# Splitting the attention's weight fold into two-part products and spreading its preparation over the first feed-forward

## What was changed

- The fold's operands are split into high parts (ScalarE, `part_high`) and low parts (GpSimd, `part_low`), and each float32 product becomes three fp32r products. The two products with one column for the biases become one row of 258 columns with the query bias as a broadcast stationary operand; VectorE turns the row into a column with the identity (`diag`). Parts of `wk`, `wq` and `wv` lie in buffers of the first phase that are free by then.
- GpSimd's additions of the repeats stand in chunks 3 to 6 of its loop, instead of behind it. The loads of `wq` and `proj` come later, since the raw down weights share their memory.
- In the first chunk TensorE's first gate product stands before the router products, all six hidden blocks before the loop, and the split of the down weights comes right after the first `gate_up` on VectorE.
- In all chunks the transposed token weights stand between the second gate and up products, and `normalise` before the first `weigh`.
- In the attention one addition of 257 columns makes the values and the shift.

```diff
+            else:
+                for c in range(2, CHUNKS):
+                    prep.rstd_of(pool, c)
+                    prep.token_weights(pool, c - 1, wb_made)
+                    if c == 3:
+                        pool.wait_ge(att_in, 16 * 9)
...
+                        add_head_group(0, 0)
+                    elif c == 4:
+                        add_head_group(0, 1)
+                        add_head_group(0, 2)
+                    elif c == 5:
+                        add_head_group(1, 0)
+                        add_biases()
+                    elif c == 6:
+                        add_head_group(1, 1)
+                        add_head_group(1, 2)
             prep.token_weights(pool, CHUNKS - 1, wb_made)
             if load is not None:
-                pool.wait_ge(att_in, 16 * 9)
-                for i, total in enumerate((load["attn"]["wq"][0], load["attn"]["proj"][0])):
-                    flat = total.rearrange("p g d -> p (g d)")
-                    pool.wait_ge(rep_in[i], 16 * (R - 1))
-                    for r in range(R - 1):
-                        nc.gpsimd.tensor_tensor(flat, flat, repeats[r], ALU.add).then_inc(folded, 1)
...
+                for n in ("proj", "wv", "bv", "bq", "wk", "wq"):
+                    fold.part_low(pool, n)
                 after.rstd_of(pool, 0)
...
+                if last and fold is not None:
+                    fold.part_high(act, "wv", [(att_in, 16 * 9), (up_made, FB * (CHUNKS - 1))])
+                    fold.part_high(act, "bv", [])
+                    fold.part_high(act, "bq", [(bq_folded, R - 1)])
+                    fold.part_high(act, "wk", [(wk_ready, 2), (dn_made, CT * (CHUNKS - 1))])
+                    fold.part_high(act, "wq", [(folded, R - 1)])
                 silu(c, 2)
...
-                weigh(c, 0)
                 if not first and not last:
                     prep.normalise(dve, c + 1)
                 elif first and not opened:
                     prep.xt_low(dve, c + 1, 1 - par, 0, misc_ps)
+                weigh(c, 0)
...
                 gate_up(0, 0)
+                weight_low(UP_READY)
             chunk(0, 0, True, False)
...
                 if not made:
                     gate(c, par, fb)
+                if fb == 1:
+                    weight(c, par)
+                if not made:
                     up(c, par, fb)
-                if fb == 0:
-                    weight(c, par)
...
-                pe.wait_ge(wlow, GATE_READY)
+                product(gate_ps[0], slice(0, P), 0, {
+                    0: [(whigh, GATE_READY), (prep.xt_hi_done, KD)], KD: [(prep.xt_lo_done, KD)],
+                    2 * KD: [(wlow, GATE_READY)]}).then_inc(gate_made, 1)
                 prep.logits(pe, 0, 0, misc_ps)
-                gate(0, 0, 0)
...
+    def part_high(self, act, n, arrived):
+        for summed_or_loaded in arrived:
+            act.wait_ge(*summed_or_loaded)
+        hi = self.parts[n][0]
+        self.nc.scalar.activation(hi[:, :, :], self.raw(n), ACT.Copy).then_inc(self.part_hi[n], 1)
+
+    def part_low(self, pool, n):
+        hi, lo = self.parts[n]
+        pool.wait_ge(self.part_hi[n], 1)
+        self.nc.gpsimd.tensor_tensor(lo[:, :, :], self.raw(n), as_f32(hi[:, :, :]), ALU.subtract).then_inc(self.part_lo[n], 1)
...
-        for m, d in enumerate(blocks):
-            group(ybias_ps[:, m:m + 1], [(wk[:, g, d], bq[:, 0, g:g + 1]) for g in gs])
-        group(cbias_ps, [(bq[:, 0, g:g + 1].broadcast_to([P, P]), wk[:, g, D:D + 1]) for g in gs])
+        group(row_ps, pairs("bq", "wk", lambda x, g: x[:, g, :].broadcast_to([P, P]))).then_inc(self.row_made, 1)
...
-            last = group(a_ps[m], [(wq[:, g, d], wk[:, g, :]) for g in gs])
+            last = group(a_ps[m], pairs("wq", "wk", lambda x, g: x[:, g, d]))
...
-            last = group(b_ps[m], [(wv[:, g, d], proj[:, g, :]) for g in gs])
+            last = group(b_ps[m], pairs("wv", "proj", lambda x, g: x[:, g, d]))
...
-                nc.vector.tensor_tensor(shift[:, t:t + 1], v_ps[:, D:D + 1], v_bias[:, D:D + 1],
-                                        ALU.add).then_inc(shift_done, 1)
-                nc.vector.tensor_tensor(v_f[:, t % 2, :], v_ps[:, 0:D], v_bias[:, 0:D], ALU.add).then_inc(v_f_done, 1)
+                nc.vector.tensor_tensor(v_f[:, t % 2, 0:D + 1], v_ps[:, 0:D + 1], v_bias[:, :],
+                                        ALU.add).then_inc(v_f_done, 1)
```

More of the change, by code:

```diff
@@ L314, in moe_phase @@
             raw_gu = sb("raw_gu", [P, KD, 2 * F])
-            raw_dn = sb("raw_dn", [P, FB, D])
+            raw_dn = fold.aw["raw_dn"]
+            fold.parts_in((h_hi, h_lo), (xt_hi, xt_lo))
             raw_rt = sb("raw_rt", [P, KD, E])
@@ L332, in moe_phase @@
             parts.append((dn_in, raw_dn[:, :, :], w["dn_hi"][:, :, :], w["dn_lo"][:, :, :]))
-            GATE_READY, UP_READY, DN_READY = 1 + KD, 1 + 2 * KD, 2 + 2 * KD
+            GATE_READY, UP_READY = 1 + KD, 1 + 2 * KD
         if load is not None or store is not None:
@@ L346, in _ @@
                         sp.dma_start(consts[n][:, :], load[n]).then_inc(att_in, 16)
-                    for n in ("wq", "wk", "wv", "proj", "bq", "bk", "bv"):
+                    for n in ("wk", "wv", "bq", "bk", "bv", "wq", "proj"):
+                        if n == "wq":
+                            sp.wait_ge(wlow, UP_READY + 1)
                         sp.dma_start(load["attn"][n][0], load["attn"][n][1]).then_inc(att_in, 16)
@@ L373, in _, with add_head_group @@
                 prep.token_weights(pool, 0, None)
-            with pool.Fori(2, CHUNKS) as c:
-                prep.rstd_of(pool, c)
-                prep.token_weights(pool, c - 1, wb_made)
+            def add_head_group(i, r):
+                total = load["attn"][("wq", "proj")[i]][0]
+                flat = total.rearrange("p g d -> p (g d)")
+                n = i * (R - 1) + r
+                pool.wait_ge(rep_in[i], 16 * (R - 1))
+                need(pool, folded, n)
+                nc.gpsimd.tensor_tensor(flat, flat, repeats[r], ALU.add).then_inc(folded, 1)
@@ new lines, in add_biases @@
+            def add_biases():
+                bq = load["attn"]["bq"][0]
+                for r in range(1, R):
+                    need(pool, bq_folded, r - 1)
+                    nc.gpsimd.tensor_tensor(bq[:, 0, :], bq[:, 0, :], bq[:, r, :], ALU.add).then_inc(bq_folded, 1)
+            if load is None:
+                with pool.Fori(2, CHUNKS) as c:
+                    prep.rstd_of(pool, c)
+                    prep.token_weights(pool, c - 1, wb_made)
+            else:
+                for c in range(2, CHUNKS):
+                    prep.rstd_of(pool, c)
+                    prep.token_weights(pool, c - 1, wb_made)
+                    if c == 3:
+                        pool.wait_ge(att_in, 16 * 9)
+                        nc.gpsimd.tensor_copy(fold.aw["wk"][:, :, D], load["attn"]["bk"][0]).then_inc(wk_ready, 1)
+                        nc.gpsimd.memset(fold.aw["wk"][:, :, D + 1], 0.0).then_inc(wk_ready, 1)
+                        add_head_group(0, 0)
[8 more added lines that the diff above has]
+                        add_head_group(1, 2)
@@ L423, in chunk @@
             def chunk(c, par, last, first=False):
[L424 to L432, removed]
+                silu(c, 0)
+                if first:
+                    prep.xt_high(act, c + 1, 1 - par, 0, misc_ps)
+                silu(c, 1)
+                hi(c, par, 0)
+                if first:
+                    prep.xt_high(act, c + 1, 1 - par, 1, misc_ps)
+                hi(c, par, 1)
                 if not last and not first:
@@ L455, in _ @@
                     weight_high(n)
+                silu(0, 0)
                 prep.logits_out(act, 0, misc_ps)
-                silu(0, 0)
+                weight_high(UP_READY)
                 prep.pair_weights(act, 0)
@@ L460, in _ @@
                 prep.xt_high(act, 1, 1, 0, early_ps)
+                silu(0, 2)
                 hi(0, 0, 0)
@@ L463, in _ @@
                 hi(0, 0, 1)
-                weight_high(UP_READY)
-            chunk(0, 0, False, first=True)
+                silu(0, 3)
+                prep.logits_out(act, 1, misc_ps)
+                hi(0, 0, 2)
+                hi(0, 0, 3)
+                silu(0, 4)
+                prep.pair_weights(act, 1)
+                hi(0, 0, 4)
+                silu(0, 5)
+                hi(0, 0, 5)
+            else:
+                chunk(0, 0, False, first=True)
             with act.Fori(0, (CHUNKS - 2) // 2) as j:
@@ L468, in _ @@
                 chunk(2 * j + 2, 0, False)
+            if fold is not None:
+                fold.part_high(act, "proj", [(folded, 2 * (R - 1))])
             chunk(CHUNKS - 1, 1, True)
@@ L530, in chunk @@
                         prep.xt_low(dve, c + 1, 1 - par, k // (CT // KD), misc_ps)
+                if opened:
+                    gate_up(c, 2)
+                    weigh(c, 2)
```

(131 more changed lines are left out.)

3 lines of the change are left out of this document (1 added, 2 removed).

## The program it belongs to

```python
x = x + 0.5 * moe(layernorm(x))    # 8 experts of 96 features, top 2
x = x + attn(layernorm(x))
x = x + 0.5 * moe(layernorm(x))

# attn: 16 query heads of 128, 4 groups of keys and values, tiled 4 times to 16
Q = x @ WQ.T + bQ
K = tile(x @ WK.T + bK); V = tile(x @ WV.T + bV)
scores = Q K^T over all 16 * 128 features, causal
Z = (softmax(scores) / sqrt(128)) @ V
return Z @ proj
```

## The kernel as it stood

| What | Value |
| --- | --- |
| Time, median of 3 runs | 673.46 us (672.76 to 676.8) |
| Time of the profiled execution | 674.17 us |
| Span in its profile | 672.3 us |
| TensorE busy | 648.9 us (97%) |
| VectorE busy | 452.7 us (67%) |
| ScalarE busy | 238.7 us (36%) |
| GpSimd busy | 110.7 us (16%) |
| Granted TensorE clock, mean | 0.997 |

### Profiler output for the unedited kernel

How to read it: one execution, slowest core, us unless ns; L and a number is a source line. 1 busy time by engine, 2 the same in 40 slices (tenths; PEclk the granted TensorE clock), 3 DMA queues, 4 the chain that set the end, 5 groups by cost and what they waited for, 6 DMA issues and landing times. The chain is left out here.

```text
span 672.3 us, 11426 instructions
## 1 busy us (share of the span) xinstructions
PE 648.9 (97%) x4032; PEld 561.0 (83%) x4032; DVE 452.7 (67%) x1294; ACT 238.7 (36%) x513; POOL 110.7 (16%) x187
## 2 busy tenths in 40 slices
PE   3999999999998998999999999999999999999998
PEld 2787878878787897899999998887888878889787
DVE  5876676766757455876876867757676666766553
ACT  3433242332423233534444444444233332333321
POOL 2111010110105402322231312101010010101100
PEclk9999999999999989999999999999999999999999
DMA  7470000000002000000000000000000000000001
GB/s 240 157 223 2 1 0 0 0 0 0 0 0 73 24 0 1 1 1 1 1 1 1 1 1 1 1 1 1 32 1 32 0 31 31 0 32 0 31 1 64
DMA packets 16455, 16.66 MB, mean 25 GB/s; under 512 B 1696, under 2 KB 15904, under 8 KB 16416
## 3 DMA queue, kind: packets, MB, share of 16 engines
q1 hardware_dynamic: 14640, 13.78, 6.4%
q10 hardware_dynamic: 1776, 2.38, 1.0%
HBM read 11.96 MB, written 4.19 MB: 24 GB/s over the span
## 5 line engine op out<-in xcount | busy, mean ns | idle before, releaser
L260 PE MATMUL s<-xt_hi,gu_hi 128*128 128x512 f32 x384 | 124.3, 405 | 0.0
L489 DVE TENSOR_TENSOR moe_gu<-moe_sg,s 128x512 f32<-128x512 f32 x96 | 65.7, 685 | 87.0 <-PE s L260 47.4
L260 PE MATMUL s<-xt_lo,gu_hi 128*128 128x512 f32 x384 | 121.0, 396 | 0.0
L260 PE MATMUL s<-xt_hi,gu_lo 128*128 128x512 f32 x384 | 120.5, 395 | 0.0
L421 ACT ACTIVATE moe_h_hi<-moe_hid 128x512 fp32r<-128x512 f32 x96 | 60.7, 632 | 159.7 <-DVE moe_hid L495 158.9
L614 PE MATMUL q<-dn_hi,moe_h_hi 128*128 128x256 f32 x384 | 109.6, 285 | 1.4 <-DVE moe_h_lo L500 1.2
L614 PE MATMUL q<-dn_hi,moe_h_lo 128*128 128x256 f32 x384 | 107.2, 279 | 0.0
L614 PE MATMUL q<-dn_lo,moe_h_hi 128*128 128x256 f32 x384 | 107.2, 279 | 0.0
L260 PEld LDWEIGHTS s<-xt_lo,gu_hi 128*128 128x128 f32 x384 | 72.3, 188 | 17.6
L260 PEld LDWEIGHTS s<-xt_hi,gu_lo 128*128 128x128 f32 x384 | 72.1, 188 | 17.6
L260 PEld LDWEIGHTS s<-xt_hi,gu_hi 128*128 128x128 f32 x384 | 68.6, 189 | 15.4 <-ACT lg_t L158 0.3
(11 more groups left out here) (162 smaller groups left out, 1070.4 us busy)
## 6 DMA issues: line engine op xcount, KB each, us to landing
x<-in_x SPq DMA_DIRECT2D x8, 512.0 KB, 3.5
out<-x SPq DMA_DIRECT2D x7, 512.0 KB, 2.9
moe_raw_gu<-in_wq SPq DMA_DIRECT2D x3, 512.0 KB, 7.6
moe_raw_gu<-in_proj SPq DMA_DIRECT2D x3, 512.0 KB, 5.0
moe_raw_gu<-in_w_gate ACTq DMA_DIRECT2D x2, 384.0 KB, 5.0
moe_raw_gu<-in_w_up ACTq DMA_DIRECT2D x2, 384.0 KB, 6.3
moe_raw_dn<-in_w_down ACTq DMA_DIRECT2D x1, 768.0 KB, 9.3
wq<-in_wq SPq DMA_DIRECT2D x1, 512.0 KB, 3.9
```

The lines of the kernel that those rows point to most:

```text
L260: last = self.nc.tensor.matmul(out, self.w[a][:, k, block_of], b[:, par, k, :], start=i == 0, stop=i == len(terms) - 1)
L489: nc.vector.tensor_tensor(gu[:, fb % 2, :], sg[:, fb % 2, :], up_ps[fb % 2], ALU.mult).then_inc(gu_done, 1)
```

## On the chip

Run time went down by 1.1%.

The changed kernel takes 666.65 us (median of 4 runs, 666.45 to 667.42) beside 673.3 us (median of 4, 672.76 to 676.8) for the kernel before. The ratio is 0.9893, with an interval of 0.9858 to 0.9927. That is 6.65 us, where 8.6 were forecast, and inside the predicted range of 660.5 to 669.5.

The account below looks back on a forecast made before the run. TensorE was taken to bound the kernel nearly everywhere (busy 648.9 of 672.3 us); minus 4.4, 1.2, 2.2, 0.8 and nothing for the attention sum to minus 8.6 us, 664.9; predicted 665 us, range 660.5 to 669.5.

Parts of the forecast that it names:

- the fold: Products before the transposes of the normalised rows: 72 split products replace 32 float32 ones, 8.6 us instead of 13.0, minus 4.4.
- The opening: First chunk: first gate product fills most of 1.7 us before router products; down weights' split costs VectorE; minus 0.8 us net.
- the token weights: Transposed token weights stand one product later (1.4 us), so most of their 2.5 us of TensorE waiting goes: minus 2.2 us.
- The additions on GpSimd: Head-group additions move from the last chunk into earlier ones and stay hidden; the down products' wait goes: minus 1.2 us.
- The forecast way to a slower kernel: Ten large GpSimd operations each hold VectorE 2.2 us with TensorE waiting: 22 us more, about 687 us; slower chance 0.05.
- The attention: In the attention one VectorE operation of 0.15 us per step goes, beside a busy TensorE: worth nothing.
- all else: Outside fold and attention: GpSimd additions minus 1.2 us, token weights' waiting minus 2.2, first chunk minus 0.8 net.

## Looking back

### Why the prediction was right in sum and where its terms were off

**The main cause is the fold.** The stretch from the first product of the attention's weights to the transposes behind it shrank from 13.02 to 8.41 us, 4.6 of the 6.65 us gained. The forecast for it was 4.4 us, from 13.0 to 8.6: 8.0 us for the 72 products, stretched to 8.6 us by the normalised rows from VectorE, for which the transposes wait. It came out the other way round. The products took 8.41 us (0.117 us each, and not 0.11), and the rows were there 8.21 us after the fold began, 0.2 us ahead of their use. The two errors nearly cancel, so that the term came this close is in part luck.

**The reason given for that term was only half of it.** The prediction counted products: 32 float32 ones against 72 split ones of 0.11 us. With the split alone taken back (float32 products, but without the one-column ones) the fold took 10.41 us and the kernel 668.33 us. So the split is worth 2.0 us, and getting rid of the 12 one-column bias products 2.6 us, more than the split. Put back alone, in place of the row's twelve split products, they made the fold 2.74 us longer (11.15 us, and 669.71 us for the kernel). Of these, 1.5 to 1.7 us is not their own time: behind them the granted clock, the share of its full clock at which TensorE may run, was 0.66 in the stretch from 235 to 240 us, and products that start 0.12 us apart at 2.4 GHz started 0.22 us apart at 1.2 GHz. The windows of the kernel before had shown the same, 0.77 and 0.89 in the two stretches of 5 us from 235 us on, 1.00 in those beside them. The prediction did not read that column, and got the sum right since a measured 13.02 us includes the slow stretch.

**The opening was mis-sized.** The forecast was that the first chunk gains 0.8 us, and that 2.2 of the 2.5 us for which TensorE waited for the token weights go, 1.4 us of them at the end of the first chunk: 2.2 us up to the second chunk. The waits for the token weights are indeed gone, all 2.5 us (1.4, 0.6 and 0.5 us in three chunks). But in the profiles the kernel was 0.47 us behind at the router products of the second chunk, 2.7 us short of the forecast. Three things, 2.6 us in all, took it:
- The rearrangement made new waits of TensorE: 0.8 us ahead of the first gate product, which now waits for ScalarE's copy of the transposed tokens, 0.4 us for a silu, and 0.4 us ahead of the first down products. Waits up to there, with one of 0.15 us that stayed, fell from 3.07 to 1.77 us, by 1.3 and not by 2.2.
- TensorE starts at half pace (0.43 us for a product of 512 columns, later 0.23), and the moment at which it doubles differs between executions: four executions of this same opening doubled at 14.9, 17.4, 18.0 and 18.1 us, the kernel before at about 15.8. The profile after had 14 slow products, that of before 8; 6 times 0.2 is 1.2 us. The new order alone doesn't do this: it also rose at 14.9 us, and the old order, put back alone, gave 666.94 us beside 666.65, and was 0.5 us behind the new one where both had about 7 slow products. That the order has no share in it isn't shown. The granted-clock column shows 1.00 in these stretches, so here the level is read from the pace. The Trainium skill, TensorE: Matmul & The Clock Gate, What's actually happening, says that the same kernel has 6, 11 or 14 slow matmuls depending on the clock gate's phase at its start; the traces here agree, with about 7, 12, 14 and 14.
- Two smaller ones: the first transposes began 0.2 us later (9.31 and 9.11 us), and the 72 down products of the first chunk took 9.46 us from the first start to the last, where it had been 9.18. No wait shows why, and the cause of both stays open.

**The additions on GpSimd: the mechanism was right, the size was a third.** Spread over the chunks, the six additions make TensorE wait nowhere, though they still hold VectorE's subtractions of two SBUF operands, as here (GpSimd's two additions end at 99.07 us, and the subtraction takes 1.63 us instead of 0.69):

```profile
93.82 5.25 POOL L383 TENSOR_TENSOR wq_proj<-wq_proj,moe_raw_gu 128x1024 f32<-128x1024 f32 x2
...
98.00 1.63 DVE L542 TENSOR_TENSOR moe_h_lo<-moe_hid,moe_h_hi 128x512 fp32r<-128x512 f32 x1
```

The lead over the kernel before shrinks by 0.2 us over those five chunks, where the down products of a chunk take 9.26 to 9.31 us from first start to last instead of 9.18; why isn't known. But one of the new subtractions, the low part of `proj`, took the place of the additions in the last chunk: during its 2.39 us from 210.32 us on, VectorE's subtraction of two SBUF operands took 1.91 us instead of 0.69, and the down products waited 0.8 us where it had been 1.2. So 0.4 us came of the 1.2, and 0.6 us more from the token weights' wait in the same chunk, which the move of the weights removed. That this subtraction is the cause is read from the overlap; moving it was not tried. The Trainium skill, GPSIMD Engine Reference, Key points, says that GpSimd shares its SBUF interfaces with VectorE, and that VectorE's instructions with two SBUF inputs contend for them; the trace agrees, since VectorE's multiplication with one operand in PSUM, at 210.75 us in the same overlap, took its usual 0.69 us. The forecast way to a slower kernel was ten such collisions of 2.2 us each, with TensorE waiting. VectorE was held four times, by 0.1 to 1.2 us, and TensorE waited in one of them, 0.8 us.

**The attention was wrong.** Dropping an operation of 0.15 us per tile was put at nothing because TensorE is busy there. With the two additions put back the kernel took 666.86 us beside 666.65, a difference within the scatter; but the attention's 31 steps from first to last value products took 178.62 us, with one addition 177.77: 0.85 us. "Busy" was 98% (171.21 of 174 us from 266 to 440 us) and not 100%: at the third tile of each sequence TensorE waited 0.14 to 0.15 us for normalised rows from VectorE, and there the step fell from 5.26 to 5.07 us.

So the terms, forecast and measured in the two profiles: fold 4.4 and 4.6; attention 0 and 0.9; all else 4.2 and about 1.2, which is the 6.7 us between the two spans (672.3 and 665.6) less 4.6 and 0.9. The forecast of 665 us was 1.65 us too low, mostly by the opening, and the attention made up for part of it. How much the new opening brings on average stays open: the scatter of the clock's rise, 1.6 us at the second chunk, is larger than its worth.

### What to carry to other kernels

A stretch of products with one column cost TensorE more than its own time here: what followed ran at 1.2 GHz for 3.4 us. So read the granted clock by windows of 5 us around every stretch of narrow products, and turn columns into rows by a broadcast stationary operand. To compare kernels at a tenth of a per cent, measure from a piece of work well behind the start to the end of the span, since the start alone scatters by more than that. An engine that is 98% busy over a phase can still wait for another at one place per loop, so small operations count at that place.

### What was not expected of the hardware

- Around the end of 2.6 us of one-column float32 products, in which TensorE's busy share was 100%, the granted clock fell to a mean of 0.66 in a stretch of 5 us (0.77 and 0.89 in two stretches of the kernel before), and rose again while dense products ran. With float32 products of 256 to 258 columns alone it stayed at 1.00.
- The same opening of the same instructions reached full pace anywhere between 14.9 and 18.1 us in four executions, worth 1.6 us at the second chunk (54.41 to 55.97 us), while the granted-clock column stayed at 1.00.
- A one-column float32 product still takes 0.22 us (2.6 us for 12), half of the 0.43 us of one with 256 columns.
